# A product-key layer that spreads weights by matmul: two parts in one 64-column matmul, sums on ScalarE and GpSimd

## The chip, the cores and the metric

The kernel runs on one core of a Trainium2 chip. A core has five engines with queues of their own: TensorE (PE; its weight loads are shown as PEld), VectorE (DVE), ScalarE (ACT), GpSimd (POOL) and SyncE (SP, which here only issues DMAs). They are ordered among each other by semaphores alone. The metric is the time of one execution on the device, in microseconds (us).

## The reference

2048 tokens of width 256 go through attention with modulation, an 8-expert layer, a second 8-expert layer and a product-key layer. The change lies in the last one:

```
q = (x_norm @ wq).reshape(B, T, HEADS, 2, DIM_KEY)
sim = einsum('bthpd,hkpd->pbthk', q, keys)
s1, i1 = top_k(sim[0], 16); s2, i2 = top_k(sim[1], 16)
all_scores = s1[..., :, None] + s2[..., None, :]
final_scores, pk = top_k(all_scores, 16)
hidden = gelu(einsum('btd,bthkd->bthk', x_norm, expert_down[final_idx]))
out = einsum('bthk,bthkd->btd', hidden * relu(final_scores), expert_up[final_idx])
```

There are 64 x 64 = 4096 pairs, 8 heads and 16 picks a head, so each token has 128 weights scattered over 4096 places.

## The kernel before

The product-key layer doesn't gather. For each tile of 128 tokens (16 tiles, `NT`) TensorE computes all 4096 hidden values (`hidden`), ScalarE applies gelu into `m.hid`, they are multiplied by a dense array G of weights, and TensorE multiplies the result by all of `up` (`outputs`). G of a token is a 128 x 32 matrix (4096 places) made by a matmul: a one-hot matrix `lo` of the 128 picks against the low index, 128 x 128, times `hw`, the one-hot of the high index (`hi`, 128 x 32) scaled by the pick's weight. For precision the fp32 weight is held as three bf16 parts (`wpart`), so `hw` has three pieces, and three matmuls of 32 columns add into PSUM.

A tile has 8 steps (`NS`) of 16 tokens (`SUB`). In a step before the change:

- ScalarE spreads the low indices over a plane (`place`, line 1634, 128x2048 bf16).
- VectorE (`spread` in `keyed_dve`) compares for `hi` (line 1675, 512 elements), for `lo` (line 1678, 2048 elements) and makes all three products `hw` (line 1681, 1536 elements).
- TensorE (`spread` in `keyed_pe`, line 1592) runs 16 x 3 matmuls into a PSUM bank.
- VectorE weighs: `m.hid` times that bank (line 1689, fp32, 512 elements).

Everything is doubled by the parity of the step. VectorE works two steps ahead: at step k it weighs step k and makes `hi`, `lo`, `hw` for step k + 2. Between the steps it runs the selection (top 16 of 64, then of 54 candidates, and the chain that turns ranks into places) of the next tile and the one after, cut into pieces that `advance` deals out by `NEXT_QUOTA` and `LATER_QUOTA`. TensorE's queue is, step by step: spread of tile i, outputs of tile i - 1 (line 1558), hidden of tile i + 1 (line 1573), at step 5 a transposition (`turn_over`, line 1582) and at the steps of `SIMILAR_AT` half of the similarities of tile i + 2 (line 1387), which ScalarE copies to SBUF (line 1396). Ahead of the loop stand the norms of the layer, with the similarities of tiles 0 and 1 within, and the hidden groups of tile 0.

Each engine's queue is written out by hand, and each goes through it in order. The line numbers here are of the kernel before.

## Time and profile before

| | |
|---|---|
| median of 3 runs | 1946.48 us (1945.25 to 1950.85) |
| the profiled execution's own time | 1940.18 us |
| its span, first to last instruction | 1938.9 us |
| busy in the span | PE 90%, PEld 80%, DVE 66%, ACT 34%, POOL 7% |
| product-key loop | first spread at 1014.8 us, last weighing at 1919.5 us |

The profile is of one execution. A row of a timeline gives a start, a duration, the engine, the line, the operation and what it writes and reads, merged when it repeats (xN). Matmul ends are modelled, so steps on TensorE are read from start to start. VectorE's instructions overlap a little too: one starts some 80 ns before the record of the last has ended.

### The profile page before, as it was taken

To read this page: it belongs to the slowest core of one execution; us is meant where nothing else is said; L and a number is where in the kernel's file an instruction comes from. 1 tells how busy PE (TensorE), PEld (TensorE's weight loads), DVE (VectorE), ACT (ScalarE), POOL (GpSimd) and SP (SyncE) were. 2 spreads that over 40 slices of the span, in tenths; PEclk is the share of its full clock that TensorE was granted. 3 is DMA by queue.
4 is the path that set the end of the run, shared out by engine and by line. 5 is a ranking of instruction groups with operands and counts; after the bars stand their busy time and mean duration, and the time that the engine had idled before them with its cause. 6 is when DMAs were issued, how large, how long until landed. Compare 5 with 4: busy or idle time off the path is not lost.

```text
span 1938.9 us, 41256 instructions
## 1 busy us (share of the span) xinstructions
PE 1748.1 (90%) x15248; PEld 1558.1 (80%) x15248; DVE 1283.6 (66%) x5267; ACT 651.0 (34%) x1562; POOL 140.2 (7%) x167
## 2 busy tenths in 40 slices
PE   7876779999963999998458999999999999999999
PEld 3444479999953999998347899999999999999998
DVE  5995521111125232332499999999999999999983
ACT  4884123333231111111333333333333333333331
POOL 0000011111051111110500000000000000000000
PEclk9997589999965999999767999999999999999998
DMA  7000355555455677775520000000000000000000
GB/s 213 13 1 12 116 183 174 196 191 172 166 180 185 200 248 251 259 255 182 174 90 2 2 4 4 4 2 4 4 5 4 4 1 4 4 4 4 5 4 6
DMA packets 91004, 171.33 MB, mean 88 GB/s; under 512 B 7989, under 2 KB 43701, under 8 KB 90422
## 3 DMA queue, kind: packets, MB, share of 16 engines
q1 hardware_dynamic: 83990, 150.07, 23.1%
q0 software_dynamic: 6816, 18.62, 3.1%
q8 instruction: 124, 2.03, 0.4%
q14 instruction: 74, 0.61, 0.1%
HBM read 152.15 MB, written 16.52 MB: 87 GB/s over the span
## 4 chain that ended last, share of the span: by engine, by line
PE 72%; DVE 14%; DMA 2%; issue 1%; POOL 1%; ACT 1%; DVEq 0%; POOLq 0%
PE banks L1592 16%; PE banks L1558 11%; PE banks L1140 11%; PE banks L1573 10%; PE banks L888 7%; PE banks L872 7%; PE banks L1165 4%; PE banks L1387 2%; PE banks L638 2%; DVE att L1678 2%; DVE att L1681 1%; DVE hs L1426 1%; POOL hs L982 1%; DVE hs L1413 1%; DMA hs<-rows_out,slots 1%
## 5 line engine op out<-in xcount | busy, mean ns | idle before, releaser
L1592 PEld LDWEIGHTS banks<-att 128*128 128x128 bf16 x6144 | 378.7, 117 | 26.6 <-issue 15.7
L1592 PE MATMUL banks<-att 128*128 128x32 bf16 x6144 | 389.5, 239 | 7.5 <-DVE att L1681 7.5
L1634 ACT COPY weights<-xg 128x2048 bf16<-128x2048 bf16 x128 | 242.8, 1897 | 317.4 <-DVE att L1678 317.0
L1558 PE MATMUL banks<-weights 128*128 128x256 f32 x1024 | 285.4, 429 | 1.0 <-DVE weights L1689 1.0
L1573 PEld LDWEIGHTS banks<-weights 128*128 128x128 f32 x2048 | 260.4, 200 | 9.3 <-issue 1.2
L1573 PE MATMUL banks<-weights 128*128 128x128 f32 x2048 | 259.5, 282 | 0.8 <-ACT weights L1307 0.8
L1558 PEld LDWEIGHTS banks<-weights 128*128 128x128 f32 x1024 | 209.2, 214 | 29.7 <-DVE weights L1689 1.1
L1678 DVE TENSOR_TENSOR att<-weights,iotap 128x2048 bf16<-128x2048 bf16 x128 | 156.0, 1218 | 1.0 <-ACT weights L1634 1.0
L1625 ACT ACTIVATE weights<-banks 128x512 f32<-128x512 f32 x128 | 76.3, 596 | 225.3 <-PE banks L1573 225.0
L940 ACT ACTIVATE ht<-banks,bcol 128x128 f32<-128x128 f32 x312 | 88.8, 368 | 186.0 <-PE banks L888 186.0
L888 PEld LDWEIGHTS banks<-tokens,weights 128*128 128x128 f32 x1248 | 147.6, 194 | 3.7 <-DVE tokens L907 1.0
L888 PE MATMUL banks<-tokens,weights 128*128 128x128 f32 x1248 | 148.2, 278 | 1.2 <-DVE tokens L907 0.6
L1140 PEld LDWEIGHTS banks<-ht,weights 128*128 128x128 f32 x1248 | 145.9, 192 | 2.0
L1140 PE MATMUL banks<-ht,weights 128*128 128x128 f32 x1248 | 146.0, 275 | 0.0
L872 PE MATMUL banks<-weights,ht 128*128 x624 | 141.0, 379 | 0.0
L1226 ACT ACTIVATE ht<-banks,bcol 128x128 f32<-128x128 f32 x156 | 44.4, 368 | 272.2 <-PE banks L1140 265.8
L872 PEld LDWEIGHTS banks<-weights,ht 128*128 128x128 f32 x624 | 115.6, 190 | 14.1
L838 POOL DMA_INDIRECT xg<-rows_in,inverse x78 | 73.7, 945 | 717.2 <-DVE inverse L807 277.6
L1212 DVE TENSOR_SCALAR ht<-banks,bcol 128x128 f32<-128x128 f32 x156 | 44.0, 345 | 118.9 <-PE banks L1140 118.9
L1681 DVE TENSOR_TENSOR att<-att,xg 128x1536 bf16<-128x1536 bf16 x128 | 121.7, 951 | 0.0
L1689 DVE TENSOR_TENSOR weights<-weights,banks 128x512 f32<-128x512 f32 x128 | 86.4, 675 | 24.6 <-PE banks L1592 24.5
L914 DVE TENSOR_TENSOR ys<-banks,ybias 128x256 f32<-128x256 f32 x39 | 16.6, 425 | 125.7 <-PE banks L872 125.7
(243 smaller groups left out, 2219.8 us busy)
## 6 DMA issues: line engine op xcount, KB each, us to landing
weights<-in_w1T SPq DMA_DIRECT2D x39, 1024.0 KB, 5.0
weights<-in_W SPq DMA_DIRECT2D x39, 1024.0 KB, 6.5
weights<-in_W SPq DMA_DIRECT2D x47, 512.0 KB, 4.0
rows_out<-ys SPq DMA_DIRECT2D x78, 128.0 KB, 1.7
weights<-in_w2T SPq DMA_DIRECT2D x8, 1024.0 KB, 11.3
weights<-in_downT SPq DMA_DIRECT2D x4, 1024.0 KB, 5.4
weights<-in_up SPq DMA_DIRECT2D x4, 1024.0 KB, 9.6
weights<-in_xT SPq DMA_DIRECT2D x4, 512.0 KB, 4.4
```

What stands on the lines that cost most here:

```text
L872: q = e.matmul(banks[:, by, 0:D], m.ht[j % 2][:, c * P:(c + 1) * P], m.weights[:, bass.ds(x * REG + 2048 + c * D, D)], start=(c == 0), sto ...
L888: q = e.matmul(banks[:, B_H + 2 * (j % 2) + half, (c % 4) * P:(c % 4 + 1) * P], w[:, k, c * P:(c + 1) * P], m.xnt[:, j % 2, k, :], start=( ...
L940: q = e.activation(m.ht[n][:, c * P:(c + 1) * P], banks[:, B_H + 2 * n + c // 4, (c % 4) * P:(c % 4 + 1) * P], ACT.Gelu, bias=m.bcol[:, n, ...
L1140: q = e.matmul(banks[:, bank, c * P:(c + 1) * P], w[:, k, c * P:(c + 1) * P], src(k), start=(k == 0), stop=(k == chunks - 1))
L1165: q = e.matmul(banks[:, A_Y + m2, 0:D], m.ht[m2][:, M1 + c * P:M1 + (c + 1) * P], m.weights[:, bass.ds(x * REG + 3072 + c * D, D)], start= ...
L1558: x = e.matmul(banks[:, B_OUT + i % 2, 0:D], m.hid[:, c, i % 2 * P:(i % 2 + 1) * P], m.up[:, c, :], start=(c == 0), stop=(c == NC - 1))
L1573: x = e.matmul(banks[:, b, h * P:(h + 1) * P], m.downT[:, c, (CQ * q + h) * P:(CQ * q + h + 1) * P], m.xnT[:, c, i * P:(i + 1) * P], start ...
L1592: x = e.matmul(banks[:, B_G + n, t * NC:(t + 1) * NC], m.lo[n][:, t, :], m.hw[n][:, part, :, t], start=(part == 0), stop=(part == 2))
L1634: e.copy(m.placed, bcast(m.turn[i % 2][:, 1, k * SUB:(k + 1) * SUB], "p (t o) -> p t o", [P, SUB, P], o=1)).then_inc(s["lo_places"], 1)
L1678: e.tensor_tensor(m.lo[n], m.placed, bcast(m.iota_lo, "p (o a) -> p o a", [P, SUB, P], o=1), ALU.is_equal).then_inc(s["lo_made"], 1)
L1681: e.tensor_tensor(m.hw[n], bcast(m.hi[n], "p (o a) t -> p o a t", [P, 3, NC, SUB], o=1), bcast(m.wpart[i % 2][:, :, cols], "p m (o t) -> p ...
L1689: e.tensor_tensor(m.hid[:, :, t0:t0 + SUB], m.hid[:, :, t0:t0 + SUB], banks[:, B_G + k % 2, :].rearrange("p (t c) -> p c t", c=NC), ALU.mu ...
```

## The change

- TensorE: the first two parts stand side by side in one matmul of 64 columns, the third is added by one of 32 columns onto the second half. Per token there are two matmuls, and G is left as two sums in PSUM. A step's spread takes two banks a parity (`B_G` 3 to 6) and is issued in halves of 8 tokens, with the outputs between them and the hidden group behind. Outputs use one bank; similarities and transpositions share bank 0.
- ScalarE: `take_parts` copies the two sums to SBUF, 512 fp32 elements each. Each gelu moves one step back.
- GpSimd, idle here before: `keyed_pool` makes the second and third product (1024 bf16 elements) and adds the two sums (512 fp32 elements).
- VectorE: one product instead of three, and the weighing one step later, reading SBUF.
- `m.sims` is a single buffer, so the similarities of tile 1 move behind the hidden groups of tile 0, and `SIMILAR_AT` moves by one.

```diff
-    m.lower = sb("lower", [P, P])
-    m.ones = sb("ones", [P, P])
+    routing = sb("routing", [P, 2 * P + TOPK * NT * NE])
+    m.lower, m.ones = routing[:, 0:P], routing[:, P:2 * P]
...
-    m.onehot = sb("onehot", [P, TOPK, NT, NE])
+    m.onehot = routing[:, 2 * P:].rearrange("p (k n e) -> p k n e", k=TOPK, n=NT)
...
-    m.ys = [sb(f"ys{n}", [P, D]) for n in range(2)]
...
-    m.sims, m.rest = [m.ht[0][:, :], m.tokens4[:, :]], m.ht[1][:, :]
+    m.sims, m.rest = m.ht[0][:, :], m.ht[1][:, :]
+
+    m.g_parts = [[m.tokens4[:, 0:512], m.tokens4[:, 512:1024]], [ys[:, :], routing[:, :]]]
...
-B_SIM, B_HID, B_G, B_OUT, B_TR = 0, 1, 3, 5, 7
+
+B_SIM, B_HID, B_G, B_OUT, B_TR = 0, 1, 3, 7, 0
...
-SIMILAR_AT = (2, 3)
+SIMILAR_AT = (3, 4)
...
         if i == 4:
-            for half in range(4):
-                similar_pe(e, m, s, half // 2, half % 2)
+            for half in range(2):
+                similar_pe(e, m, s, 0, half)
...
+    if i > 1:
+        e.wait_ge(s["rest_taken"], i - 1)
...
-    if i > 1:
-        e.wait_ge(s["sims_taken"], i - 1)
-    e.copy(m.sims[i % 2][:, half * 512:(half + 1) * 512], m.banks[:, B_SIM, :]).then_inc(s["sims_copied"], 1)
+    if i > 0:
+        e.wait_ge(s["sims_taken"], i)
+    e.copy(m.sims[:, half * 512:(half + 1) * 512], m.banks[:, B_SIM, :]).then_inc(s["sims_copied"], 1)
...
         e.wait_ge(s["packs_ready"], i + 1)
+        e.wait_ge(s["sims_copied"], 2 * min(i + 2, NT))
         if i > 0:
             e.wait_ge(s["rest_taken"], i)
         for k in range(3):
             x = e.transpose(banks[:, B_TR, k * P:(k + 1) * P], m.packs[:, k * P:(k + 1) * P], m.ident[:, :])
         x.then_inc(s["packs_turned"], 1)
 
-    def spread(i, k):
+    def spread(i, k, tokens):
+
         n, step = k % 2, NS * i + k
-        e.wait_ge(s["hot_ready"], step + 1)
-        if step > 1:
-            e.wait_ge(s["weighed_hid"], step - 1)
-        for t in range(SUB):
-            for part in range(3):
-                x = e.matmul(banks[:, B_G + n, t * NC:(t + 1) * NC], m.lo[n][:, t, :], m.hw[n][:, part, :, t],
-                             start=(part == 0), stop=(part == 2))
-        x.then_inc(s["g_done"], 1)
+        g = banks[:, B_G + 2 * n:B_G + 2 * n + 2, :].rearrange("p b f -> p (b f)")
+        if tokens[0] == 0:
+            e.wait_ge(s["hot_ready"], step + 1)
+            e.wait_ge(s["parts_hot"], step + 1)
+            if step > 1:
+                e.wait_ge(s["g_copied"], step - 1)
+        for t in tokens:
+            e.matmul(g[:, 2 * t * NC:2 * (t + 1) * NC], m.lo[n][:, t, :], m.hw[n][:, 0:2, :, t], start=True, stop=False)
+            x = e.matmul(g[:, (2 * t + 1) * NC:2 * (t + 1) * NC], m.lo[n][:, t, :], m.hw[n][:, 2, :, t], start=False, stop=True)
+        if t == SUB - 1:
+            x.then_inc(s["g_done"], 1)
 
     for q in range(NQ):
         hidden(0, q)
+    for half in range(2):
+        similar_pe(e, m, s, 1, half)
     turn_over(0)
     for i in range(NT):
         for k in range(NS):
-            spread(i, k)
-            if i > 0:
-                outputs(i - 1, k)
+            spread(i, k, range(0, SUB // 2))
+            if k > 0 and i > 0:
+                outputs(i - 1, k - 1)
+            elif k == 0 and i > 1:
+                outputs(i - 2, NQ - 1)
+            spread(i, k, range(SUB // 2, SUB))
             if i + 1 < NT:
                 hidden(i + 1, k)
                 if k == TURN_AT:
                     turn_over(i + 1)
             if i + 2 < NT and k in SIMILAR_AT:
                 similar_pe(e, m, s, i + 2, SIMILAR_AT.index(k))
+    outputs(NT - 2, NQ - 1)
     for q in range(NQ):
         outputs(NT - 1, q)
...
+    def take_parts(i, k):
+        n, step = k % 2, NS * i + k
+        g = banks[:, B_G + 2 * n:B_G + 2 * n + 2, :].rearrange("p b f -> p (b f)").rearrange("p (t m c) -> p m t c", m=2, c=NC)
+        e.wait_ge(s["g_done"], step + 1)
+        if step > 1:
+            e.wait_ge(s["weighed_hid"], step - 1)
+        for part in range(2):
+            x = e.copy(m.g_parts[n][part].rearrange("p (c t) -> p t c", t=SUB), g[:, part, :, :])
+        x.then_inc(s["g_copied"], 1)
+
+    for q in range(NQ - 1):
         gelu(0, q)
+    for half in range(2):
+        similar_act(e, m, s, 1, half)
...
+            if k == 0:
+                gelu(i, NQ - 1)
+            elif i + 1 < NT:
+                gelu(i + 1, k - 1)
+            take_parts(i, k)
+            if i + 1 < NT and k == TURN_AT:
+                turn_over(i + 1)
             if i + 2 < NT and k in SIMILAR_AT:
                 similar_act(e, m, s, i + 2, SIMILAR_AT.index(k))
+
+
+def keyed_pool(e, m, s):
+    def other_parts(i, k):
+        n, cols = k % 2, slice(k * SUB, (k + 1) * SUB)
+        e.wait_ge(s["hi_ready"], NS * i + k + 1)
+        e.tensor_tensor(m.hw[n][:, 1:3, :, :], bcast(m.hi[n], "p (o a) t -> p o a t", [P, 2, NC, SUB], o=1),
+                        bcast(m.wpart[i % 2][:, 1:3, cols], "p m (o t) -> p m o t", [P, 2, NC, SUB], o=1), ALU.mult
+                        ).then_inc(s["parts_hot"], 1)
+
+    def sum_parts(i, k):
+        one, other = m.g_parts[k % 2]
+        e.wait_ge(s["g_copied"], NS * i + k + 1)
+        e.tensor_tensor(one, one, other, ALU.add).then_inc(s["g_summed"], 1)
+
+    other_parts(0, 0)
+    other_parts(0, 1)
+    for i in range(NT):
+        for k in range(NS):
+            if k + 2 < NS:
+                other_parts(i, k + 2)
+            elif i + 1 < NT:
+                other_parts(i + 1, k + 2 - NS)
+            sum_parts(i, k)
...
-                        ALU.is_equal).then_inc(*own.up())
+                        ALU.is_equal).then_inc(s["hi_ready"], 1)
         e.wait_ge(s["lo_places"], step + 1)
         e.tensor_tensor(m.lo[n], m.placed, bcast(m.iota_lo, "p (o a) -> p o a", [P, SUB, P], o=1), ALU.is_equal
                         ).then_inc(s["lo_made"], 1)
-        e.wait_ge(own.sem, own.n)
-        e.tensor_tensor(m.hw[n], bcast(m.hi[n], "p (o a) t -> p o a t", [P, 3, NC, SUB], o=1),
-                        bcast(m.wpart[i % 2][:, :, cols], "p m (o t) -> p m o t", [P, 3, NC, SUB], o=1), ALU.mult
-                        ).then_inc(s["hot_ready"], 1)
+        e.wait_ge(s["hi_ready"], step + 1)
+        e.tensor_tensor(m.hw[n][:, 0, :, :], m.hi[n], bcast(m.wpart[i % 2][:, 0, cols], "p (o t) -> p o t", [P, NC, SUB], o=1),
+                        ALU.mult).then_inc(s["hot_ready"], 1)
 
     def weigh(i, k):
         t0 = (i % 2) * P + k * SUB
-        e.wait_ge(s["g_done"], NS * i + k + 1)
+        e.wait_ge(s["g_summed"], NS * i + k + 1)
         e.wait_ge(s["gelu_done"], NQ * (i + 1))
         e.tensor_tensor(m.hid[:, :, t0:t0 + SUB], m.hid[:, :, t0:t0 + SUB],
-                        banks[:, B_G + k % 2, :].rearrange("p (t c) -> p c t", c=NC), ALU.mult).then_inc(s["weighed_hid"], 1)
+                        m.g_parts[k % 2][0].rearrange("p (c t) -> p c t", t=SUB), ALU.mult).then_inc(s["weighed_hid"], 1)
...
-            weigh(i, k)
+            if k > 0:
+                weigh(i, k - 1)
+            elif i > 0:
+                weigh(i - 1, NS - 1)
...
+    weigh(NT - 1, NS - 1)
...
+            keyed_pool(e, m, s)
```

TensorE's queue before, at a step with a similarity half of the first tile (lines: 1592 spread, 1573 hidden, 1387 similarities):

```order
L1592 MATMUL banks<-att 128x32 [waits weighed_hid,hot_ready]
L1592 MATMUL banks<-att 128x32 x47
L1573 MATMUL banks<-weights 128x128 [waits gelu_done]
L1573 MATMUL banks<-weights 128x128 x7
L1387 MATMUL banks<-weights 128x512 [waits xn_ready,sims_copied]
L1387 MATMUL banks<-weights 128x512
```

and after, the end of such a step (1602 and 1603 spread, 1579 hidden, 1393 similarities):

```order
L1602 MATMUL banks<-att 128x64
L1603 MATMUL banks<-att 128x32
L1579 MATMUL banks<-weights 128x128 [waits gelu_done]
L1579 MATMUL banks<-weights 128x128 x7
L1393 MATMUL banks<-weights 128x512 [waits xn_ready,rest_taken,sims_copied]
L1393 MATMUL banks<-weights 128x512
L1602 MATMUL banks<-att 128x64 [waits g_copied,parts_hot,hot_ready]
L1603 MATMUL banks<-att 128x32
```

48 matmuls of 32 columns became 16 pairs, and the next spread waits for ScalarE's copies and GpSimd's products where it waited for the weighing.

TensorE's queue between the last hidden group of tile 0 and the first spread, before (1582 is the transposition):

```order
L1573 MATMUL banks<-weights 128x128 [waits gelu_done]
L1573 MATMUL banks<-weights 128x128 x7
L1582 MATMUL banks<-ident,hs 128x128 [waits packs_ready]
L1582 MATMUL banks<-ident,hs 128x128 x2
L1592 MATMUL banks<-att 128x32 [waits hot_ready]
L1592 MATMUL banks<-att 128x32 x47
```

and after:

```order
L1579 MATMUL banks<-weights 128x128 [waits gelu_done]
L1579 MATMUL banks<-weights 128x128 x7
L1393 MATMUL banks<-weights 128x512 [waits xn_ready,sims_copied]
L1393 MATMUL banks<-weights 128x512
L1393 MATMUL banks<-weights 128x512 [waits xn_ready,sims_copied]
L1393 MATMUL banks<-weights 128x512
L1589 MATMUL banks<-ident,hs 128x128 [waits sims_copied,packs_ready]
L1589 MATMUL banks<-ident,hs 128x128 x2
L1602 MATMUL banks<-att 128x64 [waits parts_hot,hot_ready]
L1603 MATMUL banks<-att 128x32
```

The two similarity halves of tile 1, which stood among the norms, are now here.

## Rows read from the trace of the kernel before

**Rows 1.** The page: busy tenths and granted TensorE clock, in 40 slices of the span.
```profile
PE   7876779999963999998458999999999999999999
PEclk9997589999965999999767999999999999999998
```

**Rows 2.** Waits from 1090 to 1850 us: who <- whom, total us, times, longest.
```profile
ACT weights L1634 <- DVE att L1678: 274.5, 94, 6.2
...
PEld banks L1592 <- DVE att L1681: 0.8, 3, 0.3
```

**Rows 3.** Timeline of PE, two kinds of step: start us, duration us, what, count.
```profile
1600.41 3.04 PE L1592 MATMUL banks<-att 128*128 128x32 bf16 x48
1603.27 1.96 PE L1558 MATMUL banks<-weights 128*128 128x256 f32 x8
1605.07 1.95 PE L1573 MATMUL banks<-weights 128*128 128x128 f32 x16
1606.85 3.04 PE L1592 MATMUL banks<-att 128*128 128x32 bf16 x48
...
1615.02 3.04 PE L1592 MATMUL banks<-att 128*128 128x32 bf16 x48
...
1623.18 3.04 PE L1592 MATMUL banks<-att 128*128 128x32 bf16 x48
1626.04 3.38 PE L1558 MATMUL banks<-weights 128*128 128x256 f32 x8
```

**Rows 4.** A window: us, PE, PEld, DVE, ACT, POOL busy, PEclk, DMA.
```profile
1014.80:1017.80 3.00, 3.00 (x49) 3.00 (x50) 2.18 (x3) 1.65 (x2) 0.00 (x0) 0.50 0.00 0
```

**Rows 5.** Groups by form, 1000 to 1938 us: busy us, mean ns | idle before.
```profile
L1681 DVE TENSOR_TENSOR att<-att,xg 128x1536 bf16<-128x1536 bf16 x128 | 121.7, 951 | 0.0
L1689 DVE TENSOR_TENSOR weights<-weights,banks 128x512 f32<-128x512 f32 x128 | 86.4, 675 | 24.6 <-PE banks L1592 24.5
L1675 DVE TENSOR_TENSOR att<-iotag,xg 128x512 bf16<-128x512 bf16 x128 | 53.7, 419 | 0.6
...
L1396 ACT COPY ht<-banks 128x512 f32<-128x512 f32 x14 | 8.2, 585 | 13.2 <-PE banks L1387 13.2
```

**Rows 6.** Timeline of DVE in tile 10 and at the start of tile 11.
```profile
1600.29 0.67 DVE L1689 TENSOR_TENSOR weights<-weights,banks 128x512 f32<-128x512 f32 x1
...
1619.60 1.22 DVE L1467 TENSOR_TENSOR weights<-ybias,thr 128x2048 bf16<-128x2048 bf16 x1
...
1625.41 0.68 DVE L1689 TENSOR_TENSOR weights<-weights,banks 128x512 f32<-128x512 f32 x1
...
1658.06 0.67 DVE L1689 TENSOR_TENSOR weights<-weights,banks 128x512 f32<-128x512 f32 x1
```

**Rows 7.** GpSimd beside DVE: timeline, then two lines' min/median/max ns.
```profile
943.67 1.38 DVE L1341 TENSOR_SCALAR att<-att,rms 128x256 f32<-128x256 f32 x4
943.74 0.95 POOL L982 DMA_INDIRECT weights<-rows_out,slots  x1 [0.30 <-issue]
...
944.99 0.95 POOL L982 DMA_INDIRECT weights<-rows_out,slots  x1 [0.30 <-issue]
945.35 0.48 DVE L1349 SCALAR_TENSOR_TENSOR att<-weights,gate,att 128x256 f32<-128x256 f32 x1
...
L1341 DVE TENSOR_SCALAR att<-att,rms x16: 333/348/552, 943.7 to 987.7; 128x256 f32<-128x256 f32 x16
...
L1349 DVE SCALAR_TENSOR_TENSOR att<-weights,gate,att x16: 483/485/486, 930.2 to 984.4; 128x256 f32<-128x256 f32 x16
```

**Rows 8.** Groups by form on POOL, 0 to 6 us.
```profile
L277 POOL IOTA iotag<- 128x312 f32 x1 | 0.7, 661 | 0.0
...
L272 POOL IOTA iota<- 128x128 f32 x1 | 0.3, 262 | 0.0
```

**Rows 9.** Timeline ahead of the first spread, DVE and PE.
```profile
997.80 0.85 DVE L1408 MAX8 hs<-tokens 128x8 f32<-128x64 f32 x6
...
1007.13 0.49 PE L1582 MATMUL banks<-ident,hs 128*128 128x128 f32 x3
```

**Rows 10.** Timeline of PE in the last tile.
```profile
1890.20 3.04 PE L1592 MATMUL banks<-att 128*128 128x32 bf16 x48
...
1894.87 1.36 PE L1592 MATMUL banks<-att 128*128 128x32 bf16 x20
```

More of the change, by code:

```diff
@@ L139, in memory @@
     m.xg = [sb(f"xg{n}", [P, D]) for n in range(3)]
-    m.ys = [sb(f"ys{n}", [P, D]) for n in range(2)]
+    ys = sb("ys", [P, 2 * D])
+    m.ys = [ys[:, n * D:(n + 1) * D] for n in range(2)]
     m.bcol = sb("bcol", [P, 2, 8])
@@ L250 @@
 wkey_done wkey_copied scaled_n n_turned xn_ready
-sims_done sims_copied sims_taken packs_ready packs_turned w_copied turn_copied rest_taken kept lo_places lo_made hot_ready g_done weighed_hid
+sims_done sims_copied sims_taken packs_ready packs_turned w_copied turn_copied rest_taken kept lo_places lo_made hi_ready hot_ready parts_hot g_copied g_summed g_done weighed_hid
 hid_done gelu_done out0_done out1_done out_added ld_store
@@ L1318, in norms_act @@
             if i == 4:
-                for half in range(4):
-                    similar_act(e, m, s, half // 2, half % 2)
+                for half in range(2):
+                    similar_act(e, m, s, 0, half)
     group(NT // 4 - 1)
@@ L1434, in select_dve @@
     picked = yield from top16(lambda g: m.top[:, g * 16:(g + 1) * 16], lambda g: m.topi[:, g * 16:(g + 1) * 16],
-                              m.sims[i % 2].rearrange("p (g k) -> p g k", k=PKEYS), m.rest.rearrange("p (g k) -> p g k", k=PKEYS))
+                              m.sims.rearrange("p (g k) -> p g k", k=PKEYS), m.rest.rearrange("p (g k) -> p g k", k=PKEYS))
     e.wait_ge(own.sem, picked)
@@ L1554, in outputs @@
                 e.wait_ge(s["ld_up"], 16 * SPLIT)
-            if i > 1:
-                e.wait_ge(s["out_added"], i - 1)
+            if i > 0:
+                e.wait_ge(s["out_added"], i)
         for c in range(CQ * q, CQ * (q + 1)):
-            x = e.matmul(banks[:, B_OUT + i % 2, 0:D], m.hid[:, c, i % 2 * P:(i % 2 + 1) * P], m.up[:, c, :],
+            x = e.matmul(banks[:, B_OUT, 0:D], m.hid[:, c, i % 2 * P:(i % 2 + 1) * P], m.up[:, c, :],
                          start=(c == 0), stop=(c == NC - 1))
@@ L1642, in turn_over @@
         e.copy(m.turn[i % 2].rearrange("p a n -> p (a n)"), banks[:, B_TR, P:3 * P]).then_inc(s["turn_copied"], 1)
-    for q in range(NQ):
+    def take_parts(i, k):
[8 more added lines that the diff above has]
+    for q in range(NQ - 1):
         gelu(0, q)
+    for half in range(2):
+        similar_act(e, m, s, 1, half)
     turn_over(0)
@@ L1654, in keyed_act @@
                 place(i + 1, k + 2 - NS)
-            if i + 1 < NT:
-                gelu(i + 1, k)
-                if k == TURN_AT:
-                    turn_over(i + 1)
+            if k == 0:
[5 more added lines that the diff above has]
+                turn_over(i + 1)
             if i + 2 < NT and k in SIMILAR_AT:
                 similar_act(e, m, s, i + 2, SIMILAR_AT.index(k))
+def keyed_pool(e, m, s):
[18 more added lines that the diff above has]
+            sum_parts(i, k)
 def keyed_dve(e, m, s, own, selections):
@@ L1679, in spread @@
                         ).then_inc(s["lo_made"], 1)
-        e.wait_ge(own.sem, own.n)
-        e.tensor_tensor(m.hw[n], bcast(m.hi[n], "p (o a) t -> p o a t", [P, 3, NC, SUB], o=1),
-                        bcast(m.wpart[i % 2][:, :, cols], "p m (o t) -> p m o t", [P, 3, NC, SUB], o=1), ALU.mult
-                        ).then_inc(s["hot_ready"], 1)
+        e.wait_ge(s["hi_ready"], step + 1)
+        e.tensor_tensor(m.hw[n][:, 0, :, :], m.hi[n], bcast(m.wpart[i % 2][:, 0, cols], "p (o t) -> p o t", [P, NC, SUB], o=1),
+                        ALU.mult).then_inc(s["hot_ready"], 1)
     def weigh(i, k):
         t0 = (i % 2) * P + k * SUB
-        e.wait_ge(s["g_done"], NS * i + k + 1)
+        e.wait_ge(s["g_summed"], NS * i + k + 1)
         e.wait_ge(s["gelu_done"], NQ * (i + 1))
         e.tensor_tensor(m.hid[:, :, t0:t0 + SUB], m.hid[:, :, t0:t0 + SUB],
-                        banks[:, B_G + k % 2, :].rearrange("p (t c) -> p c t", c=NC), ALU.mult).then_inc(s["weighed_hid"], 1)
+                        m.g_parts[k % 2][0].rearrange("p (c t) -> p c t", t=SUB), ALU.mult).then_inc(s["weighed_hid"], 1)
     def add_out(i):
         e.wait_ge(s[f"out{i % 2}_done"], NQ * (i // 2 + 1))
-        e.tensor_tensor(m.x_sb[:, i, :], m.x_sb[:, i, :], banks[:, B_OUT + i % 2, 0:D], ALU.add).then_inc(s["out_added"], 1)
+        e.tensor_tensor(m.x_sb[:, i, :], m.x_sb[:, i, :], banks[:, B_OUT, 0:D], ALU.add).then_inc(s["out_added"], 1)
     for kind in selections[0]:
```

## The prediction, made before the changed kernel ran

> **What bounds the kernel now.** I read the page first, then the waits of the stretch in question, then both busy engines in order of time. The page [rows 1] says that the second half of the span, the product-key layer, is busy on TensorE throughout, the granted clock mostly at 9 tenths. The waits between 1090 and 1850 us [rows 2] say more: only ScalarE waits much (274.5 us for VectorE's line 1678); TensorE waits 0.8 us for VectorE in its weight loads, and no row has VectorE waiting. So two engines go through 760 us nearly without a wait, and either may be the bound.
>
> TensorE in order of time [rows 3]: a step is spread (line 1592, 48 matmuls), outputs (1558), hidden (1573), at 1600.41, 1603.27 and 1605.07, and the next begins at 1606.85. That is 2.88 + 1.78 + 1.78 = 6.44 us (2.88 being 48 x 60 ns; the records' first starts blur the borders by 0.02). A step with a similarity product (1387) starts at 1615.02, the next at 1623.18: 8.16, so 1.72 more. A tile is 8 x 6.44 + 2 x 1.72 + 0.33 for the turn-over = 55.3 us. On top come falls of the clock right after a spread: outputs at 1626.04 take 3.38 instead of 1.96.
>
> VectorE in order of time [rows 6]: the weighing at step 0 of a tile starts at 1600.29, that of the next tile at 1658.06. No wait lies between, so 57.77 us is VectorE's own work for a tile. TensorE with its falls is as long. They are balanced; taking work from one alone gives almost nothing.
>
> **TensorE's part.** A spread goes from 48 matmuls to 32, half of them 64 columns wide. Is a wide one dearer? The spread at 1014.80 ran at a granted clock of 0.50 and still had 49 matmuls in 3.00 us [rows 4], about 61 ns each. 32 columns at 1.2 GHz take the array as long as 64 at 2.4 GHz, and the pitch did not move; so the pitch is not array time, and 64 columns cost 60 ns too (upper bound 73, if the extra 13 ns added up: 0.2 us a step). A step saves 16 x 60 ns = 0.96 us and is 5.48; a tile is 47.6. Cutting the spread into halves between fp32 groups should also end the falls. TensorE is then 10 us a tile faster than VectorE was, so its size no longer decides, except at the end.
>
> **VectorE's part.** The 128x1536 product (951 ns) becomes one of 128x512; a 512-element bf16 operation of the same kind takes 419 [rows 5]. Saved: 0.53 us a step, 4.26 a tile, tile 53.5. The weighing now reads SBUF instead of PSUM; no 512-element fp32 operation with two SBUF operands stands in the stretch, I keep its cost (675 ns, +-0.05 us a step). VectorE bounds the tile at 53.5 us, nearly 6 above TensorE. By this alone, over the some 116 products made while VectorE bounds: -61.7 us.
>
> **ScalarE's part.** Two copies out of PSUM a step, 585 ns each by the similarity copy [rows 5], 1.2 us. Its work of a step was 1.9 + 0.6, and it had over 460 us of waits; 3.7 us of 6.7 fits. If strided writing doubled the copies it would still fit. Cost 0 while VectorE bounds.
>
> **End and start.** In the last tile a step is spread and outputs alone, 1890.20 to 1894.87, 4.67 us [rows 10]; there TensorE bounds and some 12 steps save 0.96: -11.5, if GpSimd keeps up. After the last spread the sum goes through two copies (1.2), GpSimd's addition (1.2, below) and the weighing (0.7), where only the weighing stood, and one outputs group (1.78) covers it: +1.8.
> At the start, the similarity products of tile 1 move behind all hidden groups of tile 0. VectorE interleaves tile 1's selection with the chain of tile 0 and begins it at 997.80 [rows 9], waiting for both copies. The last hidden group ends at 1007.13 [rows 9]; two products of 0.86 with one copy each in turn (they share a bank) bring the second copy to 1010.4. VectorE is late by 12.6 us, in a stretch that it bounds: +12.6.
> Sum so far: -61.7 - 11.5 + 1.8 + 12.6 = -58.8, a span of 1880.
>
> **GpSimd, the unknown.** It gets two instructions a step: a bf16 product of 1024 elements and an fp32 sum of 512. Its trace shows no two-operand operation. From its iota of 312 elements (661 ns) against 128 (262) [rows 8] I get 2.2 ns an element at the upper end; the lower is VectorE's own speed, 419 ns for 512 [rows 5]. So the product is 0.8 to 2.3 us, the sum 0.4 to 1.2. With two operands I take the upper: 3.5 us a step, 28 a tile. That fits in 53.5.
>
> What matters is whether it stops VectorE. The trace has it beside VectorE only with its gathers. Of four scalings (line 1341) started at 943.67, with a gather at 943.74, the four take 1.38 us; the slowest of the 16 took 552 ns against a median of 348 [rows 7]: stretched by 0.2 us. The two-operand line 1349, one of them at 945.35 beside a gather from 944.99, is never above 486 ns [rows 7]. So the engines do meet on the way to SBUF, on some instructions. A gather reads only indices, the new instructions read two tensors each. Bounds: nothing (line 1349's row), or the whole length of the instruction met.
> The Trainium skill ("SBUF — State Buffer", section "Who interferes with whom") says that a VectorE instruction with two SBUF inputs contends with a GpSimd one that reads SBUF, not with one that only writes, and that the second to start is blocked until the first is through. Line 1349's row agrees with its exception, and nothing here shows its main case; by it the sum would be that of exclusion, below, without it -58.8.
>
> I take exclusion, since the new instructions differ from the gathers in just what they read, and VectorE's work of every step begins with four two-operand instructions in a row (weighing, hi, lo, product). Priced at two ends:
> - VectorE keeps the way for as long as two-operand work follows itself. After the 128x2048 compare at 1619.60 such work goes on to the weighing at 1625.41 and beyond [rows 6], about three steps a tile. The product queued on GpSimd cannot run, the sum stands behind it in its queue, and the weighing waits for the sum: 2.3 + 1.2 = 3.5 us of VectorE's idle time, three times a tile: 10.5. In the other steps the searches (one input) cover both. 14.5 tiles: +152.
> - GpSimd gets the way after the lo compare each step: the last product is held 2.3 us, eight times a tile: 18.4, so +267.
> I take the first: -58.8 + 152 = +93. Against the profiled execution's span of 1938.9 (1.3 us less than its own time of 1940.2) that is 2032 us of span, 2033 of time. The median of the runs is 6.3 us above the profiled execution: 2040. Since some of the stall will be covered by what VectorE has ahead, I write 2035.
>
> **Rivals.**
> 1. The engines hardly meet: the sum is -58.8, time 1946.5 - 58.8 = 1888. For it: line 1349's row. Against it: line 1341's 0.2 us. It decides below 3.9 us of stall a tile (the 58.8 over some 15 tiles).
> 2. They meet lightly, 0.2 us at each GpSimd instruction as at line 1341: 16 x 0.2 = 3.2 us a tile, +46, so 1946.5 - 13 = 1934. For it: the only price of a meeting that the trace has.
> 3. GpSimd is the bound: its 3.5 us a step stretched by VectorE's work to over 7.2 us. Eight times 7.5 is 60 a tile against 57.8: 1946.5 + 14.5 x 2.2 + 14 = 1992, slower. It decides once an instruction of its takes twice what I give it.
> 4. The change to TensorE doesn't do what it says and a 64-column matmul takes 73 ns: step 5.7, tile 49.3, still under VectorE: 0 but for 2 us at the end.
>
> **Numbers.** Exclusion 0.45; rival 3, 0.10; rival 1, 0.25; rival 2, 0.15; rest 0.05 near no change. What a measurement here can tell from no change is 0.3%, 6 us. Rivals 1 and 2 lie outside it on the fast side (a stall of 4 us a tile would not, 0.03 taken off), so faster 0.38, within 0.06, slower 0.56. Exclusion's own range is 1985 to 2150; with rival 1's 1888 inside at one end, 1882 to 2140.
>
> **What would show it.** TensorE: 32 matmuls in 1.92 us; starts of a spread 6 to 8 us apart, with waits for parts_hot or g_copied. VectorE: line 1737's product near 419 ns when alone; if exclusion holds, hi, lo and this product have records or gaps up to 2.3 us longer beside GpSimd, and the weighing (line 1744) waits for GpSimd's line 1706. Its first searches of tile 1 begin some 12 us late. If instead VectorE stands without waits and its instructions keep their lengths, with weighings of one tile 53.5 us from the next, rival 1 is right and I am wrong. A GpSimd without gaps is rival 3. Falls of the clock should be rare where TensorE is dense, and cost nothing where it waits.

## The result, and the profile after

The changed kernel takes 2104.58 us (median of 4 runs, 2099.2 to 2105.9) against 1945.87 (4 runs beside it, 1944.19 to 1950.85). The ratio is 1.0824, interval 1.08 to 1.0848: slower by 8%. The prediction said 2035 and slower, in a range of 1882 to 2140. The profiled execution has a span of 2098.0 us, 159.1 more than before.

The page, of the kernel after: the line of busy times, TensorE's busy tenths in 40 slices of the span ([rows 1] has those of before), and the shares of the chain of work that ended last.

```profile
PE 1778.7 (85%) x13200; PEld 1562.7 (74%) x13200; DVE 1442.5 (69%) x5267; ACT 880.6 (42%) x1818; POOL 760.2 (36%) x423
...
PE   7877599999639999964669998889888988889889
...
DVE 51%; PE 33%; POOL 3%; issue 2%; DMA 1%; ACT 1%; DVEq 0%; POOLq 0%
```

VectorE carries half of that chain. TensorE, at 9 in every slice before, now has 8s in the product-key layer: it waits. VectorE has no gap there. Its busy time rose from 1283.6 to 1442.5 us, although it does less.

The waits from 1090 to 2000 us (who <- whom: us in total, times, longest):

```profile
POOL att L1699 <- DVE att L1731: 382.2, 108, 5.1
ACT weights L1651 <- DVE att L1734: 367.2, 108, 6.4
...
PE banks L1589 <- DVE hs L1523: 53.7, 13, 4.5
```

All three wait for VectorE, and as in [rows 2] no row has VectorE waiting. The loss is thus not in its gaps but in its records. Groups by form, of the same stretch (count | busy us, mean ns | idle before):

```profile
L1699 POOL TENSOR_TENSOR att<-att,xg 128x1024 bf16<-128x1024 bf16 x108 | 375.6, 3478 | 382.2 <-DVE att L1731 382.2
...
L1737 DVE TENSOR_TENSOR att<-att,xg 128x512 bf16<-128x512 bf16 x108 | 120.2, 1113 | 0.0
...
L1731 DVE TENSOR_TENSOR att<-iotag,xg 128x512 bf16<-128x512 bf16 x108 | 45.2, 419 | 0.4
...
L1477 DVE TENSOR_TENSOR ybias<-weights,xg 128x2048 bf16<-128x2048 bf16 x14 | 42.5, 3036 | 0.5
...
L1477 DVE TENSOR_TENSOR ht<-weights,hs 128x2048 bf16<-128x2048 bf16 x13 | 29.7, 2286 | 0.0
L1504 DVE TENSOR_TENSOR ybias<-ybias 128x128 bf16<-128x128 bf16 x13 | 27.8, 2142 | 0.0
...
L1507 DVE TENSOR_SCALAR hs<-hs 128x128 bf16<-128x128 bf16 x13 | 16.7, 1284 | 0.0
...
L1477 DVE TENSOR_TENSOR ybias<-weights,hs 128x2048 bf16<-128x2048 bf16 x13 | 15.7, 1211 | 0.0
```

Two lines give the cause away by comparison with their own kind. Line 1731 and line 1737 are the same size; the first takes 419 ns, as in [rows 5], the second 1113 on average. Line 1477 runs three times a tile on 2048 elements: 1211, 2286 and 3036 ns. The added lengths come in two sizes, some 1.1 and some 1.9 us.

In order of time, DVE first, then POOL, of the kernel after:

```profile
1521.97 0.43 DVE L1737 TENSOR_TENSOR att<-att,xg 128x512 bf16<-128x512 bf16 x1
...
1522.67 1.23 DVE L1473 TENSOR_TENSOR weights<-ybias,thr 128x2048 bf16<-128x2048 bf16 x1
1523.93 3.04 DVE L1477 TENSOR_TENSOR ybias<-weights,xg 128x2048 bf16<-128x2048 bf16 x1
1526.89 2.29 DVE L1477 TENSOR_TENSOR ht<-weights,hs 128x2048 bf16<-128x2048 bf16 x1
...
1521.01 4.87 POOL L1699 TENSOR_TENSOR att<-att,xg 128x1024 bf16<-128x1024 bf16 x1 [1.67 <-DVE att L1731]
1525.85 2.25 POOL L1706 TENSOR_TENSOR tokens<-tokens 128x512 f32<-128x512 f32 x1
```

GpSimd's product is begun at 1521.01 and gets nowhere while VectorE goes through its compare, its product, a cast, a scaling and line 1473. Then it has its turn: line 1477, begun at 1523.93, needs 1.2 us and takes 3.04, and ends 1.1 us after the product has. The sum begins at once, waits for that, runs, and holds the next 1477 by 1.07 us. The two engines alternate, a whole instruction at a time. So the 4.87 us are mostly waiting; the product itself holds the way for some 1.9 us.

The first weighings of tiles 8 and 9, of the kernel after:

```profile
1581.29 0.66 DVE L1744 TENSOR_TENSOR weights<-weights,tokens 128x512 f32<-128x512 f32 x1
...
1648.87 0.68 DVE L1744 TENSOR_TENSOR weights<-weights,tokens 128x512 f32<-128x512 f32 x1
```

A tile takes 67.58 us, 57.77 before [rows 6].

To divide the 159 us among the stretches, the same place of VectorE's queue has to be taken in both kernels. The change moved each weighing one step later in it. Where tile 1 begins in this queue, the kernel before has the first weighing of tile 1, and the kernel after the last one of tile 0. At the beginnings of tiles 1, 14 and 15, of the kernel before:

```profile
1080.75 0.66 DVE L1689 TENSOR_TENSOR weights<-weights,banks 128x512 f32<-128x512 f32 x1
...
1831.55 0.66 DVE L1689 TENSOR_TENSOR weights<-weights,banks 128x512 f32<-128x512 f32 x1
...
1883.96 0.69 DVE L1689 TENSOR_TENSOR weights<-weights,banks 128x512 f32<-128x512 f32 x1 [3.42 <-PE banks L1592]
```

and of the kernel after:

```profile
1098.27 0.67 DVE L1744 TENSOR_TENSOR weights<-weights,ys 128x512 f32<-128x512 f32 x1
...
1976.87 0.67 DVE L1744 TENSOR_TENSOR weights<-weights,ys 128x512 f32<-128x512 f32 x1
...
2038.40 0.69 DVE L1744 TENSOR_TENSOR weights<-weights,ys 128x512 f32<-128x512 f32 x1 [1.16 <-POOL ys L1706]
```

From that the 159 us divide:

| stretch | before | after | difference |
|---|---|---|---|
| up to tile 1 | 1080.75 | 1098.27 | +17.5 |
| tiles 1 to 13 | 750.80 | 878.60 | +127.8 |
| tile 14 | 52.4 | 61.5 | +9.1 |
| tile 15 and the end | 55.0 | 59.6 | +4.6 |

### The profile page after: what moved, and what is told of

It is laid out like the page before. It is cut to its first block, busy times and chain, and to the rows that moved or that the text cites. A ratio compares the mean times of both kernels' runs of the same rounds, so it can differ in the third digit from the quotient of the medians.

```text
span 2098.0 us, 37804 instructions
## 1 busy us (share of the span) xinstructions
PE 1778.7 (85%) x13200; PEld 1562.7 (74%) x13200; DVE 1442.5 (69%) x5267; ACT 880.6 (42%) x1818; POOL 760.2 (36%) x423
## 4 chain that ended last, share of the span: by engine, by line
DVE 51%; PE 33%; POOL 3%; issue 2%; DMA 1%; ACT 1%; DVEq 0%; POOLq 0%
PE banks L1143 10%; PE banks L891 7%; PE banks L875 6%; DVE att L1734 6%; DVE att L1737 6%; DVE hs L1419 3%; DVE weights L1744 3%; DVE hs L1432 3%; PE banks L1168 3%; DVE ybias L1477 3%; DVE ht L1422 2%; DVE hs L1414 2%; DVE hs L1427 2%; DVE ybias L1483 2%; DVE att L1731 2%
## 5 line engine op out<-in xcount | busy, mean ns | idle before, releaser
L1699 POOL TENSOR_TENSOR att<-att,xg 128x1024 bf16<-128x1024 bf16 x128 | 437.6, 3419 | 487.8 <-DVE att L1731 487.8
L1602 PE MATMUL banks<-att 128*128 128x64 bf16 x2048 | 389.1, 295 | 55.1 <-issue 44.9
L1603 PE MATMUL banks<-att 128*128 128x32 bf16 x2048 | 379.4, 240 | 0.0
L1564 PE MATMUL banks<-weights 128*128 128x256 f32 x1024 | 298.7, 445 | 12.9 <-DVE x_sb L1749 12.3
L1602 PEld LDWEIGHTS banks<-att 128*128 128x128 bf16 x2048 | 239.8, 117 | 79.6 <-issue 63.6
L1579 PE MATMUL banks<-weights 128*128 128x128 f32 x2048 | 276.3, 293 | 0.8 <-ACT weights L1311 0.8
L1579 PEld LDWEIGHTS banks<-weights 128*128 128x128 f32 x2048 | 259.3, 206 | 1.2 <-issue 1.2
L1603 PEld LDWEIGHTS banks<-att 128*128 128x128 bf16 x2048 | 239.5, 117 | 24.1 <-issue 11.6
L1564 PEld LDWEIGHTS banks<-weights 128*128 128x128 f32 x1024 | 217.5, 223 | 47.6 <-DVE weights L1744 16.5
L1737 DVE TENSOR_TENSOR att<-att,xg 128x512 bf16<-128x512 bf16 x128 | 161.4, 1261 | 0.0
L1668 ACT COPY tokens<-banks 128x512 f32<-128x512 f32 x128 | 123.5, 1068 | 15.5 <-PE banks L1603 15.5
```

Of the source, the lines that this page charges most:

```text
L1564: x = e.matmul(banks[:, B_OUT, 0:D], m.hid[:, c, i % 2 * P:(i % 2 + 1) * P], m.up[:, c, :], start=(c == 0), stop=(c == NC - 1))
L1579: x = e.matmul(banks[:, b, h * P:(h + 1) * P], m.downT[:, c, (CQ * q + h) * P:(CQ * q + h + 1) * P], m.xnT[:, c, i * P:(i + 1) * P], start ...
L1602: e.matmul(g[:, 2 * t * NC:2 * (t + 1) * NC], m.lo[n][:, t, :], m.hw[n][:, 0:2, :, t], start=True, stop=False)
L1603: x = e.matmul(g[:, (2 * t + 1) * NC:2 * (t + 1) * NC], m.lo[n][:, t, :], m.hw[n][:, 2, :, t], start=False, stop=True)
L1668: x = e.copy(m.g_parts[n][part].rearrange("p (c t) -> p t c", t=SUB), g[:, part, :, :])
L1699: e.tensor_tensor(m.hw[n][:, 1:3, :, :], bcast(m.hi[n], "p (o a) t -> p o a t", [P, 2, NC, SUB], o=1), bcast(m.wpart[i % 2][:, 1:3, cols], ...
```

## The experiments

Two theories on the main loss: **A**, exclusion, VectorE and GpSimd hold each other up for whole instructions when both read SBUF; **B**, GpSimd is simply too slow and its queue the bound. And one on TensorE, **C**: a spread did not get shorter because each column that a matmul fetches costs time, the columns lying 32 bytes apart.

### GpSimd only writes

This kernel has no second and third product and no sum: GpSimd fills the same buffers with index numbers.

```diff
-        e.tensor_tensor(m.hw[n][:, 1:3, :, :], bcast(m.hi[n], ...), bcast(m.wpart[i % 2][:, 1:3, cols], ...), ALU.mult
-                        ).then_inc(s["parts_hot"], 1)
+        e.iota(m.hw[n][:, 1:3, :, :], [[0, 2], [1, NC], [0, SUB]], ...).then_inc(s["parts_hot"], 1)
...
-        e.tensor_tensor(one, one, other, ALU.add).then_inc(s["g_summed"], 1)
+        e.iota(one, [[1, 512]], ...).then_inc(s["g_summed"], 1)
```

> The changed kernel, but GpSimd's two instructions of a step only write (index patterns of the same 1024 and 512 elements into the same places) and read nothing, so the outputs are not the reference's. Theory A (exclusion: a GpSimd instruction that reads SBUF and a VectorE instruction with two SBUF inputs hold each other off for their whole length): the stretched VectorE records (line 1737 at 2340 ns, line 1477 at 3040) return to 405 and 1230 ns, VectorE's own work of a tile is 53.5 us; since a pair of matmuls turned out to start 177 ns after the last instead of 120, TensorE needs 55.0 us a tile and bounds: tile 55 to 56, time 1905 to 1925. Theory B (any GpSimd work beside VectorE slows it, or the products come late through the semaphores): tile stays at 65 us or more, time above 2060.

Measured: 1920.58 us (2 runs) against 1946.13, ratio 0.9876 (0.982 to 0.9933), span 1922.7. Groups by form, 1090 to 1850 us:

```profile
L1699 POOL IOTA att<- 128x1024 bf16 x110 | 143.1, 1301 | 558.2 <-DVE att L1731 558.2
...
L1731 DVE TENSOR_TENSOR att<-iotag,xg 128x512 bf16<-128x512 bf16 x110 | 45.9, 417 | 21.2 <-PE banks L1603 20.8
L1737 DVE TENSOR_TENSOR att<-att,xg 128x512 bf16<-128x512 bf16 x110 | 45.7, 415 | 0.0
```

Line 1737 is back at 415 ns, and line 1477 takes 1.2 us all three times. The queue, the semaphores and the bytes written are the same: what stretched VectorE's two-input instructions was GpSimd's reading. A holds for them. It isn't the whole rule, as a cast shows below, under "Both removed". A tile is 55.45 us, not 53.5, and VectorE waits 20.8 us for TensorE in this stretch: with the stretching gone, TensorE is the bound, which the prediction had put 6 us a tile below. (This run also makes GpSimd's instructions shorter, 1.3 and 0.56 us, so it doesn't refute B by itself; that GpSimd waits 382 us for VectorE in the kernel after does.)

### GpSimd only sums

VectorE makes all three products again, GpSimd keeps the sums.

```diff
-            e.wait_ge(s["parts_hot"], step + 1)
...
-        e.tensor_tensor(m.hw[n][:, 0, :, :], m.hi[n], ...
+        e.tensor_tensor(m.hw[n], bcast(m.hi[n], "p (o a) t -> p o a t", [P, 3, NC, SUB], o=1), ...
```

> The changed kernel with all three products back on VectorE; GpSimd only adds the two sums. Outputs complete. Theory A: VectorE's tile is 57.8 us plus a hold of up to 1.1 us at each of 8 sums, of which some meet searches: 59 to 66 us a tile, time 1970 to 2070. Theory B', that only the long bf16 products hurt: 57.8 us a tile, time about 1955.

Measured: 2024.28 us (one run), span 2023.0, a tile of 62.4 us, 4.7 above before. DVE and POOL at one of its meetings:

```profile
1533.80 1.16 DVE L1724 TENSOR_TENSOR att<-iotag,xg 128x512 bf16<-128x512 bf16 x1
...
1532.84 1.83 POOL L1705 TENSOR_TENSOR tokens<-tokens 128x512 f32<-128x512 f32 x1 [6.36 <-ACT tokens L1667]
```

The sum was under way when the hi compare began, and that took 1.16 us for 0.42. Five of a tile's eight sums meet something, for 0.75 to 1.08 us each. The other three run beside searches and cost nothing. The remaining 5.2 us of a tile are the products: some 9.6 us of stretching in the kernel after, less the 4.3 that moving them saves.

### Contiguous columns, in the kernel after and in the one before

The one-hot products are laid out with 16 tokens innermost, so the 32 columns that a matmul fetches lie 32 bytes apart. Both kernels read 64 or 32 neighbouring elements of the same buffer instead. G then holds other sums than it should; the number and the sizes of the matmuls are the same.

```diff
-            e.matmul(..., m.hw[n][:, 0:2, :, t], start=True, stop=False)
-        x = e.matmul(..., m.hw[n][:, 2, :, t], start=False, stop=True)
+            e.matmul(..., m.hwf[n][:, 2 * t * NC:2 * (t + 1) * NC], start=True, stop=False)
+        x = e.matmul(..., m.hwf[n][:, 1024 + t * NC:1024 + (t + 1) * NC], start=False, stop=True)
```

> The changed kernel, with the moving operands of the spread read as 64 and 32 neighbouring elements instead of elements 16 apart (32 bytes); the values are then the wrong ones, counts and sizes the same. Theory C (the pitch is the fetch of a strided moving operand, 1.8 ns an element whatever the clock): the pair falls from 177 ns to 90 or less. Theory D (a matmul of 64 columns costs its 117 ns by its width or by its output): 177 ns stays. Time near 2104 either way, as VectorE bounds.

> The kernel before, with the moving operand of the spread read as 32 neighbouring elements (wrong values, same counts). Theory C: the pitch falls from 60 ns to 25 to 40, a spread from 2.88 to under 2 us, but the time moves by less than 1% since VectorE's 57.8 us a tile bound as well. Theory D: 60 ns stays.

PE in the kernel after, at a spread:

```profile
1582.84 0.30 PE L1602 MATMUL banks<-att 128*128 128x64 bf16 x1
1582.96 0.24 PE L1603 MATMUL banks<-att 128*128 128x32 bf16 x1
1583.02 0.30 PE L1602 MATMUL banks<-att 128*128 128x64 bf16 x1
```

and with contiguous columns:

```profile
1584.28 0.19 PE L1603 MATMUL banks<-att 128*128 128x64 bf16 x1
1584.31 0.18 PE L1604 MATMUL banks<-att 128*128 128x32 bf16 x1
1584.34 0.19 PE L1603 MATMUL banks<-att 128*128 128x64 bf16 x1
```

From one start to the next: a 64-column matmul 0.12 us and a 32-column one 0.06 with the columns apart; about 0.03 each with them together. These rows are at the granted clock of 2.4 GHz. At 1.2 GHz a pair still takes 0.18 us with the columns apart, and 0.08 with them together. C holds: the pitch was fetching, 1.8 ns a column. A pair costs 0.18 us where three narrow ones cost 0.18 too, so a spread takes 16 x 0.177 = 2.83 us against 2.88. The wide matmul bought TensorE nothing. The Trainium skill ("SBUF — State Buffer", section "Door 1: The DMA port swizzle") says that SBUF is read in lines of 16 bytes and that each access that crosses to a new line pays a penalty; at 32 bytes every column does, and the trace agrees, with 1.8 ns as the price here. No run has a distance between 2 and 32 bytes, so none shows where the price begins.

In the kernel after nothing came of it: 2105.99 us (one run), span 2104.7, a tile of 67.58, since VectorE bounds it. In the kernel before, 1917.29 (one run) against 1946.13. Its tile stays at 57.74, VectorE's own work; PE in its last tile:

```profile
1890.80 1.35 PE L1593 MATMUL banks<-att 128*128 128x32 bf16 x48
...
1893.81 1.35 PE L1593 MATMUL banks<-att 128*128 128x32 bf16 x48
```

A step there is 3.01 us where it was 4.67 [rows 10]. That is where most of the gain lies: of the 22.9 us of span less than before, 21.0 are in tiles 14 and 15. It was more than the under 1% expected.

### Both removed

GpSimd writes only, and the columns are contiguous: the two edits above in one kernel. It is the changed kernel without either of its two troubles.

> The changed kernel with both suspected costs taken out at once: GpSimd only writes, and the spread reads neighbouring elements (values wrong, all counts kept). If exclusion and the strided fetch are all that was missed, VectorE bounds at 53.5 us a tile without stretched records, and the time is the sum worked out before the run without contention, 1888 (1880 to 1900). If something else costs (ScalarE's copies, the late start being larger), it stays above 1905.

Measured: 1882.47 us (2 runs) against 1942.46, ratio 0.9692 (0.9653 to 0.9731), span 1880.6. Its weighings that begin tiles 9 and 10:

```profile
1528.10 0.68 DVE L1745 TENSOR_TENSOR weights<-weights,tokens 128x512 f32<-128x512 f32 x1
...
1581.95 0.68 DVE L1745 TENSOR_TENSOR weights<-weights,tokens 128x512 f32<-128x512 f32 x1
```

That is 53.85 us a tile, without a wait of VectorE. One thing is still stretched in it, once a tile. POOL, then DVE:

```profile
1536.71 0.56 POOL L1706 IOTA tokens<- 128x512 f32 x1
...
1536.77 0.58 DVE L1465 CAST ybias<-hs 128x128 bf16<-128x128 uint32 x1
```

The cast has one input, the iota reads nothing, and yet the cast takes 0.57 us on average beside it, here and in the first experiment, in every tile but the first; in the kernel before it takes 0.26. Up to the start of the next compare it costs 0.25 us more. In the kernel after, the same cast stands beside a product of GpSimd's that is still waiting, and takes 0.27. So writing alone leaves the two-input instructions be, and holds this cast.

VectorE's own work after the change is therefore 53.85 - 0.25 = 53.6 us a tile, and the kernel after loses 67.6 - 53.6 = 14.0 us a tile to stretching.

### The halves alone

The kernel before, with each spread in two halves around the outputs, and nothing else moved but the gelus by one step.

```diff
-            spread(i, k)
-            if i > 0:
-                outputs(i - 1, k)
+            spread(i, k, range(0, SUB // 2))
+            if k > 0 and i > 0:
+                outputs(i - 1, k - 1)
...
+            spread(i, k, range(SUB // 2, SUB))
```

> The kernel before with the spread cut into halves of 24 matmuls, outputs between, hidden behind; nothing else. Outputs complete. If falls of the clock come from whole spreads of 2.9 us, the low stretches between 1100 and 1800 us (some 20 of them before) go, TensorE needs 55.3 us a tile instead of 58.0 and VectorE bounds at 57.8: time within 0.5% of before. If they come from something else, as many low stretches stay.

Measured: 1942.67 us (one run) beside 1942.46. Groups of PE from 1100 to 1800 us, of this kernel:

```profile
L1558 PE MATMUL banks<-weights 128*128 128x256 f32 x776 | 199.4, 402 | 0.0
```

and of the kernel before:

```profile
L1558 PE MATMUL banks<-weights 128*128 128x256 f32 x768 | 215.2, 430 | 0.0
```

The outputs matmuls, which ran behind the falls of the clock in [rows 3], are 28 ns shorter, and the granted clock of the stretch is 0.99 instead of 0.96. By these two profiles the halves do end most of the falls. It is worth nothing while VectorE bounds.

### A version without the troubles

ScalarE has room, so it widens the operands: it copies the high index and the three weight parts into planes with the token outermost. VectorE compares and multiplies these; columns are contiguous, GpSimd stays idle, everything else is as before. The output is computed in full.

```diff
+        e.copy(m.hi[n], bcast(m.turn[i % 2][:, 0, cols], "p (t o) -> p t o", [P, SUB, NC], o=1)
+               ).then_inc(s["hi_placed"], 1)
+        e.wait_ge(s["kept"], i + 1)
+        e.copy(m.hw[n], bcast(m.wpart[i % 2][:, :, cols], "p m (t o) -> p m t o", [P, 3, SUB, NC], o=1)
+               ).then_inc(s["w_placed"], 1)
...
-                x = e.matmul(..., m.lo[n][:, t, :], m.hw[n][:, part, :, t],
+                x = e.matmul(..., m.lo[n][:, t, :], m.hw[n][:, part, t, :],
```

> The kernel before with ScalarE spreading the high index and the three weight parts into planes ordered by token (two more copies a step, 512 and 1536 elements, about 0.6 and 1.5 us), so that TensorE's moving operand is 32 neighbouring elements with the right values. VectorE's instructions keep their sizes. Theory C: pitch 25 ns, VectorE's 57.74 us a tile bounds, time as with wrong values, 1917 (ratio 0.98 to 0.99). If ScalarE's longer chain makes VectorE wait, 1925 to 1970.

Measured: 1933.83 us (10 runs) against 1942.46 (13 runs), ratio 0.9957 (0.9943 to 0.9972). Waits, 1090 to 1850 us:

```profile
PEld banks L1596 <- DVE att L1719: 102.5, 49, 4.3
```

TensorE now waits for VectorE all through, as it should, but a tile is 58.3 us instead of 57.8. Once a tile, in VectorE's shortest step, ScalarE is late with the widened high index. ACT, then DVE:

```profile
1348.57 1.90 ACT L1638 COPY weights<-xg 128x2048 bf16<-128x2048 bf16 x1 [2.85 <-DVE att L1713]
1350.37 0.61 ACT L1645 COPY att<-xg 128x512 bf16<-128x512 bf16 x1
...
1351.12 0.43 DVE L1711 TENSOR_TENSOR att<-att,iotag 128x512 bf16<-128x512 bf16 x1 [0.38 <-ACT att L1645]
```

ScalarE begins its copies when the lo compare is done, and the second ends at 1350.98; VectorE has ended its other work at 1350.73. Near the end a step is 4.20 us, which is ScalarE's 1.90 + 0.61 + 1.47 and its wait between; shorter than 4.66, longer than the 3.0 of contiguous columns alone.

### GpSimd where nothing can meet it

The same kernel, but in four of the eight steps (those in which VectorE goes from the lo compare to its searches) GpSimd makes the whole product of 1536 elements and VectorE none. The output is computed in full.

```diff
-BY_POOL_AT = ()
+BY_POOL_AT = (1, 5, 6, 7)
```

> As e7, and GpSimd makes the whole 1536-element product in those four of eight steps (1, 5, 6, 7) in which VectorE goes on with searches, which read one tensor. Theory A (exclusion only against two-input instructions): about 3 us on GpSimd each, covered by some 4 us of searches; VectorE saves 4 x 0.87 us a tile and is at 54.3, time 1865 to 1885 (ratio near 0.965). If searches are held off as well, or the product comes too late for TensorE, it is 1900 or above.

Measured: 1890.01 us (4 runs) against 1942.46, ratio 0.9732 (0.97 to 0.9764). It beats both kernels, but missed the 1865 to 1885 expected. POOL, and DVE beside it:

```profile
1501.15 3.13 POOL L1694 TENSOR_TENSOR att<-att 128x1536 bf16<-128x1536 bf16 x1 [23.23 <-ACT att L1648]
...
1513.81 4.01 POOL L1694 TENSOR_TENSOR att<-att 128x1536 bf16<-128x1536 bf16 x1 [2.53 <-DVE att L1711]
...
1513.65 1.22 DVE L1713 TENSOR_TENSOR att<-weights,iotap 128x2048 bf16<-128x2048 bf16 x1
1518.37 0.67 DVE L1726 TENSOR_TENSOR weights<-weights,banks 128x512 f32<-128x512 f32 x1
```

The product waits for the lo compare (4.01 against 3.13 us), then runs beside searches, and is through before the next instruction with two SBUF inputs. No row of VectorE in this stretch is longer than alone. A tile is 54.75 us, 3 less than before. What is left over the expectation is what the last kernel showed (the widening late once a tile, the step of the end bound by ScalarE) and 53.5 us, from 1090 to 1850 us, in which TensorE waits for GpSimd's products.

## Why the prediction was right, and where it was not

**What bounds (right).** VectorE's 57.8 us a tile was its own work: taking 1.7 us a step off TensorE, with contiguous columns, left the tile at 57.74.

**VectorE's part (right).** 53.5 us a tile was predicted, and 53.6 measured with both troubles removed and the held cast taken off. The weighing from SBUF takes 674 to 679 ns, as from PSUM.

**Exclusion (right as a mechanism, mis-sized).** The term was +10.5 us a tile, chosen as the lower of two prices (10.5 and 18.4); it measures 14.0. The failed step is the choice that each step would go one way or the other. In the trace of the kernel after, line 1737 is held 1.9 us in three steps of a tile and not in five, line 1477 twice (1.8 and 1.07), line 1504 by 1.9, line 1507, one of 1483 and one of 1446 by 1.1 each. Together with 0.2 at another of 1446 these holds are 14.0 us. So GpSimd takes its turn between instructions that follow each other closely, and VectorE pays for it, rather than GpSimd starving and VectorE waiting for the sum in the weighing: those waits, on which the price rested, hardly exist before the last tiles. The size of one hold, 2.3 + 1.2 by the iotas [rows 8], was near: 1.9 + 1.1. The Trainium skill ("SBUF — State Buffer", section "Who interferes with whom") gave the rule for instructions with two inputs, and for them the runs agree with both of its halves: reading stretches, writing alone does not. The price as worked out had no place for holds of one-input instructions, and there are such: line 1507 here, and the cast beside an iota. Which of the two is let through after the lo compare, in three steps one way and in five the other, no run here tells.

**The rivals.** Rival 1's 1888 us is what the kernel takes when the engines don't meet and the columns are contiguous (1882); with reading they meet. Against rival 2, 0.2 us a meeting, stand holds of 1.1 and 1.9 us; against rival 3, GpSimd's 382 us of waits.

**TensorE's part (wrong).** "64 columns cost 60 ns too (upper bound 73)" is the step that failed: 117 ns. The argument from [rows 4] was that a pitch which doesn't move with the clock isn't array time. That is true, and shows only that it is something else. The step took the something else for a cost per matmul; it was one per column. A spread saved 0.05 us instead of 0.96, rival 4 was right in kind and far too small, and the -11.5 us of the last tile was never there. With GpSimd only writing, this made TensorE the bound at 55.45 us, and left the step of the last tile at 4.62 us, 4.66 before the change. From tile 15 to the end that kernel takes 7.0 us more than the kernel before, where 9.7 less was predicted.

**End (wrong by its size).** In the last tile a step is 5.60 us, not 3.7. DVE and POOL of the kernel after:

```profile
2046.94 2.35 DVE L1737 TENSOR_TENSOR att<-att,xg 128x512 bf16<-128x512 bf16 x1
2050.46 0.69 DVE L1744 TENSOR_TENSOR weights<-weights,ys 128x512 f32<-128x512 f32 x1 [1.17 <-POOL ys L1706]
...
2045.96 3.04 POOL L1699 TENSOR_TENSOR att<-att,xg 128x1024 bf16<-128x1024 bf16 x1 [1.14 <-DVE att L1731]
2048.97 1.45 POOL L1706 TENSOR_TENSOR ys<-ys,routing 128x512 f32<-128x512 f32 x1
```

Here alone the predicted picture is seen: product, sum and then the weighing, which waits for it, in one chain of 5.6 us. "If GpSimd keeps up" was the condition, and it didn't. But the first experiment, in which GpSimd's instructions are short, shows that only 0.04 us a step would have been saved if it had.

**Start (right).** The idle time was found, 14.5 us for 12.6:

```profile
1005.99 0.86 DVE L1414 MAX8 hs<-ht 128x8 f32<-128x64 f32 x6 [14.54 <-ACT ht L1402]
```

With both troubles removed it is 13.8 us, and tile 1 begins in VectorE's queue at 1089.12, 8.4 us late. Predicted without contention were 12.6 - 4.3 = 8.3. The sum behind the 12.6 has a slip: it takes 0.86 us for a half of the similarities on TensorE, where the prediction's own reading of [rows 3] gives 1.72, and what it adds up ends at 1010.0 and not at 1010.4. In the kernel with both troubles removed the halves take 1.9 us each, from 1006.41 and 1008.97, and the second copy ends at 1011.58.

That the kernel after is 17.5 us late at tile 1, for 18.8 predicted, is in part luck. Its TensorE began the hidden groups of tile 0 6.4 us sooner in the profiled execution (984.33 for 990.77); the four other kernels profiled with this start-up begin them between 990.7 and 991.8. Against that stands exclusion in tile 0: from its first lo compare to the beginning of tile 1 the kernel after takes 77.9 us, and 64.7 when GpSimd only writes. That is 13.2 us for the one tile, where 10.5 were predicted.

**ScalarE (right that it costs nothing, wrong in length).** A copy takes 1032 to 1083 ns and not 585. It writes elements 64 bytes apart, which the similarity copy does not; that this is the reason is not shown. Twice the length was allowed for, and fitted.

**The sum without contention.** 1880 was predicted as span, 1880.6 measured with both troubles removed. Part of that is luck. Against the kernel before, the start fits (+8.4 for +8.3); tiles 1 to 13 gave 51.3 us for 55.4, and 3.3 of the difference are the held cast; tile 14 gave 6.3 for 2.1. The end gave 9.1 for 9.7, but through contiguous columns, and not through fewer matmuls, as predicted. With the columns as they are, and GpSimd only writing, the span is 1922.7, that of the first experiment.

The predicted +93 and the measured +159 of span, by the stretches of the table above (a tile at 10.5 - 4.26 = +6.24):

| stretch | predicted | measured | missed |
|---|---|---|---|
| up to tile 1 | 12.6 + 6.2 = +18.8 | +17.5 | -1.3 |
| tiles 1 to 13 | 13 x 6.24 = +81.1 | +127.8 | 46.7 |
| tile 14 | half of 6.24 = +3.1 | +9.1 | 6.0 |
| tile 15 and the end | -11.5 + 1.8 = -9.7 | +4.6 | 14.3 |

Of the 46.7, 13 x 3.5 = 45.5 are the price of exclusion and the rest is VectorE's own work. So the size of this one term is some two thirds of the miss. The 64-column matmul, the one wrong reason, cost the forecast the end.

## What to carry to other kernels

Before giving GpSimd a share of VectorE's work, list what VectorE runs at that time: beside searches its help was free here, beside two-input work on SBUF, and beside some casts and scalings, each instruction of GpSimd's that meets one is paid for in whole or nearly so, and the engine that is the bound pays it. A cost that doesn't follow the clock need not be one per instruction: see whether it follows the number of elements before instructions are made wider. And a record's length on GpSimd is no price: 3.0 to 4.9 us stood for 1.9 of work.
